# Attention of a ViT tower: bf16 part stacks and their transposes against fp32 products of 32 rows, in one schedule for all images

## What was changed

Both layers are rebuilt. The bf16 parts, their stacks and the transposes of the stacks are gone. Keys and queries lie head by head on 32-partition groups in fp32 (two heads of 16 rows in one group; the keys exist twice, each time with the other head's rows zeroed by the scale of the eviction), and a score product has 32 rows. Layer b makes keys and queries transposed at once by the projection; layer a turns the rotated ones with eight fp32 transposes an image. All 16 images of the two layers (8 and 8) go through one schedule of steps of two heads, offsets in `AT` from the step at which an image's exponentials begin; a step makes the transposed scores of two heads and the scores of two other heads ten steps ahead, which lie in the other two row groups. One exponential covers two heads. The causal mask is added on VectorE in the reduction that takes the maxima, and by GpSimd on the exponentials, not by products. Small products and their evictions share one PSUM bank in a fixed order.

```diff
-PARTS = 6
-KS = PARTS * D
...
+JOBS = 2 * B
+SCORE_AT = -10
+FIRST, LAST = -32, 8 * JOBS + 18
+AT = (
+    dict(stat=-21, norm=-20, tokens=-19, kq0=-18, kq1=-17, cos=-17, turn=-16, sums=-16, v=-15, add=-15, root=-15,
+         scale=-14, kturn=-13, qturn=-12, column=-11, vb=-3, kcb=-2, maxima=-2, mx=-1, ec=2,
+         out0=10, out1=11, on=12, proj=13),
+    dict(statx=-22, normx=-21, stat=-21, norm=-20, affine=-19, tokens=-16, kp=-15, qp=-13, v=-12, bias=-11, column=-11,
+         qcb=-10, ck=-9, cq=-7, m3c=-6, vb=-3, kcb=-2, maxima=-2, mx=-1, ec=2,
+         out0=10, out1=11, otc=11, on=12, proj=13, res=14, stat3=15, norm3=16, affine3=17, gateT=21, gate=22),
+)
+CLASS_AT = (
+    dict(stat=-31, norm=-30, tokens=-29, k=-28, sums=-28, root=-28, v=-27, scale=-27, on=-26, kturn=-25, proj=-24),
+    dict(statx=17, normx=18, stat=18, norm=19, affine=20, tokens=22, k=24, ksc=26, q=30, v=32, bias=32,
+         out=132, on=133, proj=134, res=135, stat3=136, norm3=137, affine3=138, gateT=143, gate=144),
+)
+EARLY = ("tokens", "k", "q", "v", "out", "kq0", "kq1", "kp", "qturn", "ec", "out1", "ck", "gateT", "gate")
+LATE = ("proj", "out0", "kturn", "qp", "on", "mx", "cq")
...
-        def pe_stacks(pe, L, c, steps=range(4)):
-            for s in steps:
-                j, h0 = s // 2, 8 * (s % 2)
-                for q, (st, ps, out_sem, used) in enumerate(((KSt, bank5, L.kt_ps, L.kt), (QSt, bank6, L.qt_ps, L.qt))):
-                    if s == 0:
-                        pe.wait_ge(L.rest, 8 * c + 6 + 2 * q)
-                        after(pe, used, 4 * c)
-                    else:
-                        pe.wait_ge(used, 4 * c + s)
-                    pv = ps[:, :].bitcast(BF16)
-                    for n in range(8):
-                        mm = pe.transpose(pv[0:KS, n * P:(n + 1) * P],
-                                          st[:, j, h0 + n, :, :].rearrange("p a d -> p (a d)"), identb)
-                    mm.then_inc(out_sem, stack_steps(c, s))
...
+        def pe_project_t(pe, n, kind):
+            after(pe, b7_done, USE[kind, n])
+            o = 0 if kind == "kp" else C
+            for blk in range(2):
+                for k in range(KC):
+                    mm = pe.matmul(bank7[:, blk * SEQ:(blk + 1) * SEQ], wqkv[1][:, k, o + blk * P:o + (blk + 1) * P],
+                                   hnT[:, k:4:2, :], start=(k == 0), stop=(k == KC - 1), skip_group_check=True)
+            mm.then_inc(b7_full, 1)
+        def pe_turn(pe, n, kind):
+            after(pe, b7_done, USE[kind, n])
+            pe.wait_ge(chain, 8 * CHAIN[n] + 8)
+            o = 0 if kind == "kturn" else C
+            for blk in range(2):
+                if is_class(n):
+                    mm = pe.transpose(bank7[:, blk * B:(blk + 1) * B], qkc[0:B, 0, blk * P:(blk + 1) * P], ident[0:B, 0:B])
+                else:
+                    for j in range(2):
+                        mm = pe.transpose(bank7[:, blk * SEQ + j * P:blk * SEQ + (j + 1) * P],
+                                          yb[:, j, o + blk * P:o + (blk + 1) * P], ident)
+            mm.then_inc(b7_full, 1)
...
+        def pe_scores(pe, s):
+            n, p = t_pair(s)
+            m, r = s_pair(s)
+            if m is not None:
+                if (s - SCORE_AT) % 8 == 0:
+                    pe.wait_ge(b7_done, USE["qturn" if layer_of(m) == 0 else "qp", m] + 1)
+                    pe.wait_ge(col0, m + 1)
+                after(pe, s_max, s - SCORE_AT)
+            if n is not None:
+                if p == 0:
+                    pe.wait_ge(b7_done, USE["mx", n] + 1)
+                    if layer_of(n) == 1:
+                        pe.wait_ge(mc, 10 * (n - B) + 10)
+                after(pe, exps, s - 1 if layer_of(n) == 0 else s)
+            sel = tabb("sel").rearrange("p (t q) -> p t q", q=P)
+            for i in range(2):
+                if n is not None:
+                    q0 = 1 + i * P if layer_of(n) == 0 else 0
+                    for h in (2 * p, 2 * p + 1):
+                        pe.matmul(score_t_ps(n, h, i), key_of(n, h, slice(1 + i * P, 1 + (i + 1) * P)),
+                                  query_of(n, h, slice(q0, T)), start=True, stop=False, skip_group_check=True)
+                if m is not None:
+                    for h in (2 * r, 2 * r + 1):
+                        mm = pe.matmul(score_ps(m, h, i), query_of(m, h, slice(1 + i * P, 1 + (i + 1) * P)),
+                                       key_of(m, h, slice(0, 1 + (i + 1) * P) if layer_of(m) == 0 else slice(1, T)),
+                                       start=True, stop=True, skip_group_check=True)
+                    if i == 1:
+                        mm.then_inc(s_ps, 1)
+                if n is not None:
+                    for h in (2 * p, 2 * p + 1):
+                        mm = pe.matmul(score_t_ps(n, h, i), sel[head_rows(h), h // 4, :], M3[n % 2][head_rows(h), q0:T],
+                                       start=False, stop=True, skip_group_check=True)
+                    if i == 1:
+                        mm.then_inc(t_ps, 1)
...
+        def act_project_t(act, n, kind):
+            act.wait_ge(b7_full, USE[kind, n] + 1)
+            if kind == "kp":
+                after(act, t_ps, 8 * (n - 2))
+            for blk in range(2):
+                ps = bank7[:, blk * SEQ:(blk + 1) * SEQ]
+                if kind == "kp":
+                    for slot in range(2):
+                        e = act.activation(KM[n % 3][:, slot, blk, 1:T], ps, ACT.Identity,
+                                           bias=pk[:, 2 + 2 * slot + blk:3 + 2 * slot + blk], scale=pvec[:, 6 + slot:7 + slot])
+                else:
+                    e = act.activation(QF[n % 3][:, blk, 1:T], ps, ACT.Identity, bias=pk[:, 6 + blk:7 + blk], scale=D ** -0.5)
+            e.then_inc(b7_done, 1)
+        def act_exp(act, s):
+            n, p = t_pair(s)
+            if n is not None:
+                act.wait_ge(t_ps, s + 1)
+                after(act, pv, (s - (3 if 8 * B <= s < 8 * B + NPT // 2 else 4)) // 2 + 1)
+                a = 2 * p % NPT
+                if layer_of(n) == 0:
+                    e = act.activation(PTa[:, a:a + 2, 0:SEQ + P], psT[:, 2 * (p % 2):2 * (p % 2) + 2, 0:SEQ + P], ACT.Exp)
+                else:
+                    e = act.activation(PT[:, a:a + 2, :].rearrange("p h (i q) -> p (h i) q", i=2), psT[:, :, 0:T], ACT.Exp)
+                e.then_inc(exps, 1)
...
+        def dve_max(dve, s):
+            n, p = s_pair(s)
+            if n is not None:
+                dve.wait_ge(s_ps, s - SCORE_AT + 1)
+                for h in (2 * p, 2 * p + 1):
+                    c = 4 * (h % 4) + h // 4
+                    if layer_of(n) == 0:
+                        for j in range(2):
+                            e = dve.tensor_tensor_reduce(SJ[:, h % 2, j, 0:1 + (j + 1) * P], score_ps(n, h, j),
+                                                         tabb("mask")[:, P * (1 - j):T], 1.0, NEG, ALU.add, ALU.max,
+                                                         NM[n % 2][:, j, c:c + 1])
+                    else:
+                        e = dve.tensor_reduce(NM[n % 2][:, :, c:c + 1], bank(5 + h % 2)[:, :].rearrange("p (j q) -> p j q", j=2),
+                                              AX, ALU.max)
+                e.then_inc(s_max, 1)
+        def pool_mask(pool, s):
+            n, p = t_pair(s)
+            if n is not None and layer_of(n) == 0:
+                pool.wait_ge(exps, s + 1)
                 settle(pool)
+                a = 2 * p % NPT
+                w = PTa[:, a:a + 2, :].rearrange("p h (i q) -> p (h i) q", i=2)[:, :, 0:P]
+                pool.affine_select(w, w, [[0, 4], [1, P]], ALU.is_ge, 0.0, base=0, channel_multiplier=-1).then_inc(masked, 1)
...
+        def pe_attention(pe):
+            pe.wait_ge(in_tabb, 16)
+            for s in range(FIRST, LAST):
+                for n in who(s, "tokens"):
+                    pe_tokens(pe, n)
...
+                pe_scores(pe, s)
...
+                for n, g in pv_group(s):
+                    pe_values(pe, n, g)
```

More of the change, by code:

```diff
@@ L54, in class_row, with max_row, head_at, is_class @@
     return 32 * (h // 4) + h % 4
+def max_row(h, part):
+    return 32 * (h % 4) + 4 * part + h // 4
+def head_at(p, blk):
+    return 8 * blk + 4 * (p % 32 // 16) + p // 32
+JOBS = 2 * B
[16 more added lines that the diff above has]
+LATE = ("proj", "out0", "kturn", "qp", "on", "mx", "cq")
+def is_class(n):
+    return isinstance(n, str)
+def layer_of(n):
+    return "ab".index(n) if is_class(n) else n // B
+def pair_of(n):
+    return 0 if is_class(n) else n % B + 1
+def who(s, kind):
+    found = [name for name, at in zip("ab", CLASS_AT) if at.get(kind) == s]
+    for layer in range(2):
+        if kind in AT[layer]:
+            n, r = divmod(s - AT[layer][kind], 8)
+            if r == 0 and layer * B <= n < (layer + 1) * B:
+                found.append(n)
+    return found
+def count(*kinds):
+    at = {}
+    for s in range(FIRST, LAST):
```

(221 more changed lines are left out.)

1471 lines of the change are left out of this document (583 added, 888 removed).

## The computation

```python
def _L0_attn_ref(x, W_kqv, W_proj, q_norm_w, k_norm_w):      # layer a, causal, 16 heads of 16
    k, q, v = jnp.split(x @ W_kqv.T, 3, axis=2)              # then to heads
    q = _rms_norm(q * cos + _rotate_half(q) * sin, q_norm_w)
    k = _rms_norm(k * cos + _rotate_half(k) * sin, k_norm_w)
    scores = jnp.einsum('bhtd,bhsd->bhts', q, k) / jnp.sqrt(jnp.float32(D))
    att = jax.nn.softmax(jnp.where(causal, -jnp.inf, scores), axis=-1)
    return merge(jnp.einsum('bhts,bhsd->bhtd', att, v)) @ W_proj.T

def _L0_ffn_ref(x, ...):                                     # layer b, no mask, then the experts
    hn = _layernorm(x, ln1_g, ln1_b)
    q, k, v = hn @ wq + bq, hn @ wk + bk, hn @ wv + bv       # to heads
    attn = jax.nn.softmax(jnp.einsum('bhqd,bhkd->bhqk', q, k) / jnp.sqrt(D), axis=-1)
    x = x + (merge(jnp.einsum('bhqk,bhkd->bhqd', attn, v)) @ wo + bo)
    ...                                                      # routing, and one expert for each token
```

## Where the time went without the edit

| what | value |
|---|---|
| median of three runs | 1055.43 us |
| the profiled execution, its span | 1053.2 us, 1051.2 us |
| PE, PEld busy | 824.3 us (78%), 619.1 us (59%) |
| DVE, ACT, POOL busy | 648.3 us (62%), 398.1 us (38%), 317.2 us (30%) |
| chain that ended last | PE 49%, DVE 27%, issue 8%, DMA 7% |

### Its profile

One profiled execution on the slowest core, in us unless ns is written; L12 is line 12 of the kernel. 1 busy time (PEld: TensorE's weight loads), 2 busy tenths in 40 slices (PEclk: granted clock), 3 DMA queues, 4 the chain that ended last, 5 costly groups with the idle time before them and its releaser, 6 DMA issues.

```text
span 1051.2 us, 22533 instructions
## 1 busy us (share of the span) xinstructions
PE 824.3 (78%) x8138; PEld 619.1 (59%) x8139; DVE 648.3 (62%) x1626; ACT 398.1 (38%) x681; POOL 317.2 (30%) x355
## 2 busy tenths in 40 slices
PE   0066457899898999845899999999996359999996
PEld 0055235676676667514566666667764258888886
DVE  8993667976887785145677876876751433433433
ACT  0001334655656564303245635544642032332320
POOL 5781332323223330032113323332223312222221
PEclk9999876999999999968799999999998569999999
DMA  3026400000000010000000000000000791111110
GB/s 99 0 58 197 161 1 2 1 2 1 2 2 0 0 55 2 1 11 1 1 1 2 21 22 2 21 20 0 22 22 20 261 341 41 51 56 45 36 54 1
DMA packets 31777, 42.98 MB, mean 41 GB/s; under 512 B 14003, under 2 KB 22732, under 8 KB 31440
## 3 DMA queue, kind: packets, MB, share of 16 engines
q1 hardware_dynamic: 26544, 30.33, 8.7%
q0 software_dynamic: 3072, 8.42, 2.7%
q10 hardware_dynamic: 2080, 3.15, 1.0%
HBM read 32.94 MB, written 9.99 MB: 41 GB/s over the span
## 4 chain that ended last, share of the span: by engine, by line
PE 49%; DVE 27%; issue 8%; DMA 7%; ACT 4%; POOL 3%; DVEq 1%; SPq 0%; ACTq 0%; POOLq 0%
PE psB L523 6%; PE psT L857 5%; PE psB L871 5%; DMA rows<-x_rows,idx 4%; PE psB L549 4%; PE psB L639 4%; PE psB L565 3%; PE psT L616 3%; DVE NM L1272 3%; PE psT L621 3%; DMA out<-rows 2%; PE psB L664 2%; PE psB L632 2%; PE psB L529 2%; PE psB L586 2%
## 5 line engine op out<-in xcount | busy, mean ns | idle before, releaser
L616 PE MATMUL psT<-QT,KT 96*128 96x257 bf16 (+2 forms) x512 | 127.3, 263 | 0.7 <-ACT PT L976 0.7
L621 PE MATMUL psT<-M,tableb 96*128 96x257 bf16 (+2 forms) x512 | 121.2, 261 | 0.0
L976 ACT ACTIVATE PT<-psT 128x514 f32<-128x514 f32 x128 | 76.2, 598 | 111.2 <-PE psT L621 110.2
L565 PE MATMUL psB<-KT,QT 96*128 96x256 bf16 (+2 forms) x512 | 94.7, 268 | 22.8 <-DVE NM L1272 14.1
L1537 DVE TENSOR_SCALAR rows<-psT,b1t 128x128 f32<-128x128 f32 x192 | 54.1, 345 | 65.7 <-PE psT L857 65.7
L857 PE MATMUL psT<-xT,rows 128*128 128x128 f32 x768 | 92.5, 280 | 0.0
L1274 DVE TENSOR_REDUCE NM<-psB 128x2 f32<-128x512 f32 x128 | 83.4, 688 | 13.4 <-PE psB L565 12.8
L857 PEld LDWEIGHTS psT<-xT,rows 128*128 128x128 f32 x768 | 89.5, 195 | 1.0 <-issue 0.2
L871 PE MATMUL psB<-w,rows 128*128 x384 | 86.7, 379 | 0.0
L1272 DVE TENSOR_REDUCE NM<-psB 128x1 f32<-128x129 f32 (+1 forms) x256 | 75.1, 350 | 17.4 <-PE psB L568 16.4
L974 ACT ACTIVATE PT<-psT 128x384 f32<-128x384 f32 x128 | 61.4, 487 | 53.8 <-PE psT L621 53.6
(11 more groups left out here) (264 smaller groups left out, 1748.5 us busy)
## 6 DMA issues: line engine op xcount, KB each, us to landing
w<-in_w SPq DMA_DIRECT2D x8, 1024.0 KB, 12.0
w1a<-in_w SPq DMA_DIRECT2D x8, 512.0 KB, 7.2
w1b<-in_w SPq DMA_DIRECT2D x8, 512.0 KB, 12.5
x_rows<-rows SPq DMA_DIRECT2D x7, 513.0 KB, 4.1
x_lane<-xs_sb ACTq DMA_DIRECT2D x32, 64.0 KB, 2.2
rows<-x_lane SPq DMA_DIRECT2D x32, 64.0 KB, 2.5
wqkv<-in_wqkv SPq DMA_DIRECT2D x2, 768.0 KB, 5.3
vecs<-in_vecs SPq DMA_DIRECT2D x2, 640.0 KB, 7.0
```

The costliest lines, as they stand in the source:

```text
L565: mm = pe.matmul(ps, QT[buf][:, h, 1 + j * P:1 + (j + 1) * P], KT[buf][:, h, keys], start=True, stop=not L.causal, skip_group_check=True)
L616: pe.matmul(ps, KT[buf][:, h, 1 + i * P:1 + (i + 1) * P], QT[buf][:, h, q0:T], start=True, stop=False, skip_group_check=True)
L621: mm = pe.matmul(ps, tabb("sel", KS)[:, h * P:(h + 1) * P], M3[buf][:, q0:T], start=False, stop=True, skip_group_check=True)
L976: e = act.activation(PT[h % NPT][:, :, :], psT[:, 2 * (h % 2):2 * (h % 2) + 2, 0:T], ACT.Exp)
```

## Timing with the edit

Change in run time: -5.2%.

The median of four runs is 1001.49 us (998.89 to 1002.92) against 1055.74 us before (1055.43 to 1057.27): a ratio of 0.9476, 95% interval 0.9454 to 0.9498, 54 us less. The profiled execution has a span of 996.9 us (1051.2 before).

| stretch | before, us | after, us | difference |
|---|---|---|---|
| start to layer a's first exponential | 173.5 | 180.9 | +7.4 |
| layer a, first to last exponential | 261.9 | 272.2 | +10.3 |
| from there to layer b's first exponential | 87.0 | 5.8 | -81.2 |
| layer b, first to last exponential | 273.9 | 277.1 | +3.2 |
| from there to the end | 254.9 | 261.0 | +6.1 |

A forecast was written before the change was run, and what follows sets the result against it. The prediction took TensorE as the nearest bound through both attention layers (busy 133.93 of 140 us) and summed 70 us of its work, 20 us of waits and 25 us at the joint to 115 us, so 940 us, range 865 to 1030.

The forecast's parts named there:

- 25 us for the joint: Between the attention layers, 440 to 490 us, TensorE is busy only 25.75 us; one schedule for both closes about 25 us.
- 90 us for the rounds: Inside both attention layers: 70 us of TensorE work over 16 images, plus an estimated 20 us from freed engines and shorter waits.
- Four row groups would overlap as column groups do: Score products: four fp32 products on four row groups take 0.54 us, as the values product's column groups do; half step 0.65 us.
- 4 to 5 us an image would come off TensorE: Both attention layers: dropped stack transposes and causal mask products take 4 to 5 us an image off TensorE, 70 us for 16.
- A smaller work of TensorE would become time: Both attention layers: with TensorE as nearest bound, its 70 us less work was counted in full as time saved.
- Less work for VectorE and ScalarE would shorten the waits: Both attention layers: evictions and splits that go with the stacks free VectorE and ScalarE and shorten waits, an estimated 20 us.
- 41 us an image: Second attention layer before the change: 78 two-tile exponentials, sixteen to an image, in 200 us, so an image takes about 41 us.

## Review

### Why the forecast had the direction right and more than twice the gain

The change was forecast to save 115 us (1055 to 940) and saved 54 (1055.74 to 1001.49). The main cause of what was measured is the joint between the two attention layers: 87.0 us between layer a's last and layer b's first exponential became 5.8. With layer b put 28 steps later and everything else as changed, the joint was 80.8 us again and the kernel took 1046.43 us in one run: 45 of the 54 us are the single schedule, 9 us the rest of the rebuilding. The forecast had it the other way round, 25 us for the joint and 90 us for the rounds.

1. **Four row groups would overlap as column groups do, 0.65 us for half a step.** Right: 0.64 us measured (1.28 us a step). With the second pair of heads put on the same two row groups a step took 2.15 us and the kernel 1136.52 us. The Trainium skill, "TensorE: Matmul & The Clock Gate", Part 3, gives 3.07 times for four row tiles of 32 rows at 512 columns; the trace agrees that row groups run side by side, with starts 0.01 us apart, but no run here has one group alone to compare with its factor.

2. **4 to 5 us an image would come off TensorE, 70 us in all.** The size was near, the use of it was not. It is best read where the clock is held up: with idle products put into TensorE's waits, an image took TensorE, without its idle time and without those products (4.4 and 1.0 us), 26.3 us in layer a and 32.2 us in layer b; before it was 33.5 and 35.9. That is 7.2 and 3.7 us an image, for eight images each an estimated 87 us.

3. **A smaller work of TensorE would become time.** This is the step that failed. Per image in the middle of the layers, TensorE's idle time grew from 3.2 to 7.0 us in layer a and from 1.9 to 3.6 us in layer b, 45 us over 16 images if all were like these. And the changed kernel's products took 29.3 and 33.1 us instead of the 26.3 and 32.2 above. Part of them ran at the lower clock: 8.2 us of each image's 36.3 in layer a stood at 1.2 GHz, none before; two score products that took 0.48 us at 299.04 us took 0.80 us at 305.26, in such a stretch. That is another 31 us, an estimate from the same two runs. Of the 87 us, 45 and 31 were given back, and 11 became time: the rounds went from 36.7 to 36.3 us an image in layer a and from 37.8 to 36.7 in layer b.

4. **Less work for VectorE and ScalarE would shorten the waits, 20 us.** The sign was wrong. VectorE did become freer (192.67 to 125.34 us in layer b), but the busy share wasn't what TensorE waited for. In the changed kernel TensorE makes its small products in a fixed order and through one PSUM bank, and it can't pass one whose bank is not yet evicted or whose input is not yet made. Of its 48 us of waits in layer a, 24 were for evictions of that bank, some with a wait for an input hidden behind them, and 14 for inputs that VectorE had not yet made. Taking away one link did not help by itself: without the square root's table loads 7.9 us of waits went and 6.7 us came elsewhere, and the kernel took 1007.74 us, 6 more; with a second bank for the second output half the waits for the halves went in layer a, but the key transposes' wait for VectorE's norm chain, their input, rose from 2.1 to 23.1 us (999.92 us). What did help was that chain itself: with the square root left out and the chain's five small operations cut from 64 columns to 8, the kernel took 984.79 us and layer a 263.0 instead of 272.2.

5. **The joint would close by about 25 us.** Mis-sized by three: 81 us closed. The forecast counted TensorE's idle time in the 50 us from 440 to 490 us. But the joint reaches on to layer b's first exponential at 522 us, and the products that ran in it were the fronts of layer b, at a granted clock of 0.74; the single schedule puts them under layer a's rounds. They aren't free there: with the layers apart layer a took 252.9 us, with the fronts inside 272.2. The forecast's 41 us an image has the same root, since its window of 200 us began ahead of the first exponential; the pace was 37.8 us.

6. **Nothing was put down for the two ends.** The start became 7.4 us and the end 6.1 us longer. The cause stays open.

That the clock is worth time is shown by the idle products: with them, and one wait added that guards the bank that they write, TensorE did 4.4 us more an image in the middle of layer a, the clock of that layer rose from 0.91 to 0.98, and the layer became 10 us shorter. The kernel became 10 us shorter in the profiled execution and 15 by the median (986.37 us). The Trainium skill, "TensorE: Matmul & The Clock Gate", Part 1, says of the array's clock that "the default state is throttled, and activity releases the throttle"; the trace of this run agrees, 0.91 to 0.98.

What stays open: why the clock falls. The waits alone do not explain it. With the score products on two row groups TensorE was idle less than in the changed kernel (33 us against 50 in layer a, 26 against 32 in layer b), and yet the clock was lower, 0.82 and 0.83. With the second bank 10.3 us of waits went in layer b without a gain, while its clock fell from 0.96 to 0.93. Whether the idle products help because they fill the waits, or by what they are, full-height bf16 products among products of 32 rows, was not tried. Nor was it tried which chain would set the pace of the rounds if the second bank and the short norm chain were put together.

### What to carry to other kernels

Work taken off the busiest engine is worth its time only if the engine is not made to wait instead: before pricing it, list which evictions and which inputs its next products will wait for, and which other work stands ahead of them on their engine. A wait that the profile puts down to a bank may hide one for an input right behind it; look at when that input was ready. Where two phases follow each other, measure the joint from the last full-rate step of one to the first of the other, not the idle time in it. And compare TensorE's granted clock before and after: part of what a change saves can go into products at the lower clock.

### What the runs showed of the hardware that was not expected

- Products that nobody reads made the kernel faster: 13 to 21 bf16 products of 512 columns an image in layer a and 5 in layer b, in places where TensorE would have waited, took 15 us off the whole (1001.49 to 986.37).
- TensorE's granted clock is part of a schedule's price, and idle time alone does not tell it: layer a had 0.99 before with 22 us idle, 0.91 after with 50 us idle, and 0.82 on two row groups with 33 us idle.
- Eight fp32 products of 32 rows and 256 or 257 columns and four bf16 ones take 1.28 us on four row groups and 2.15 us on two.
